# Weighted values with the values stationary: heads in pairs on two column groups of TensorE, in the local attention of a two-layer block

## The diff under test

The values become the stationary operand (128 keys by 64 channels) and the transposed probabilities the moving one (128 keys by 128 queries). Two heads go to the two halves of the columns, so the product comes out transposed, with channels on the partitions. The transposes of o (To) fall away; in their place the inverse sums are written out for each channel, transposed (Ti), copied to SBUF and multiplied with the transposed product. The split into float32r halves is made from SBUF by ScalarE and VectorE some steps later, and the output projection comes later in ORDER. The weighted values of two heads run together at every second step. The tables of k are negated, so that the scores are negative; the mask adds a large positive number, the minimum is taken in place of the maximum, and one instruction of VectorE scales by the norm of q and gives the minimum, which is the bias of the exponential. The separate product that gave minus_top is gone.

```diff
-    return np.stack([qk_scale * cos * decay, qk_scale * sin * decay, cos / decay, sin / decay]).astype(np.float32)
+    return np.stack([qk_scale * cos * decay, qk_scale * sin * decay, -cos / decay, -sin / decay]).astype(np.float32)
...
-    NEG = -1e30
+    BIG = 1e30
...
     ORDER = [(0, "Tq1"), (0, "Tk1"), (1, "q2"), (3, "v2"), (5, "k2"), (7, "q3"), (9, "Tq2"), (9, "k3"),
-             (11, "Tk2"), (15, "To0"), (17, "o0"), (17, "v3"), (18, "Tq3"), (18, "Tk3"), (22, "To1"),
-             (24, "Th0'"), (24, "o1"), (24, "Th1'"), (24, "Th2'"), (26, "Th3'"), (26, "q0'"), (28, "k0'"),
-             (30, "To2"), (31, "q1'"), (32, "o2"), (33, "Tq0'"), (33, "v0'"), (34, "Tk0'"), (37, "k1'"),
-             (38, "To3"), (38, "v1'"), (40, "o3")]
+             (11, "Tk2"), (12, "Ti0"), (15, "v3"), (18, "Tq3"), (18, "Tk3"), (19, "o0"), (20, "Ti1"),
+             (24, "Th0'"), (25, "Th1'"), (25, "Th2'"), (26, "Th3'"), (26, "q0'"), (27, "o1"), (28, "k0'"),
+             (28, "Ti2"), (31, "q1'"), (33, "Tq0'"), (33, "v0'"), (34, "Tk0'"), (35, "o2"), (36, "Ti3"),
+             (37, "k1'"), (38, "v1'"), (41, "o3")]
...
-        top, minus_top = sb("top", [P, 4]), sb("minus_top", [P, 4])
-        prob, probT = sb("prob", [P, 4, KEYS]), sb("probT", [P, 2, KEYS])
-        total, inverse = sb("total", [P, 2, HEADS]), sb("inverse", [P, 2, HEADS])
-        o = sb("o", [P, 2, D])
-        oT_hi, oT_lo = sb("oT_hi", [P, K, S], F32R), sb("oT_lo", [P, K, S], F32R)
+        low = sb("low", [P, 4])
+        prob, probT = sb("prob", [P, 4, KEYS]), sb("probT", [P, 4, KEYS])
+        total, inverse = sb("total", [P, 2, HEADS]), sb("inverse", [P, 2, D])
+        inverseT, oT = sb("inverseT", [P, 2, D]), sb("oT", [P, 2, D])
+        oT_hi, oT_lo = sb("oT_hi", [P, 2, K, P], F32R), sb("oT_lo", [P, 2, K, P], F32R)
...
-            pool.affine_select(out=own, in_=own, compare_op=ALU.is_ge, fill=NEG, base=0, pattern=[[-1, P]],
+            pool.affine_select(out=own, in_=own, compare_op=ALU.is_ge, fill=BIG, base=0, pattern=[[-1, P]],
...
-                elif kind == "To":
-                    pe.wait_ge(o_done, n * J + (j + 3))
+                elif kind == "Ti":
+                    pe.wait_ge(inverse_done, n * J + (j + 1))
                     for k in range(K):
-                        mm = pe.transpose(out[:, k * P:(k + 1) * P], o[:, j % 2, k * P:(k + 1) * P], ident[:, :])
+                        mm = pe.transpose(out[:, k * P:(k + 1) * P], inverse[:, j % 2, k * P:(k + 1) * P], ident[:, :])
                 else:
                     pe.wait_ge(w_lo_done, 4)
-                    wait_read(pe, order, f"To{j}", after)
-                    t = slice(j * P, (j + 1) * P)
+                    pe.wait_ge(oT_lo_done, n * J + (j + 3))
                     for k in range(K):
-                        mm = matmul3(pe, out[:, :], oT_hi[:, k, t], oT_lo[:, k, t], w_hi[:, 3, k, :], w_lo[:, 3, k, :],
+                        mm = matmul3(pe, out[:, :], oT_hi[:, j % 2, k, :], oT_lo[:, j % 2, k, :], w_hi[:, 3, k, :], w_lo[:, 3, k, :],
...
+                pe.wait_ge(probT_done[i % 2], n * (ITEMS // 2) + (i // 2 + 1))
                 for b in range(keys_of[i // HEADS] // P):
                     mm = pe.transpose(t_bank[i % 2][:, b * P:(b + 1) * P], prob[:, i % 4, b * P:(b + 1) * P], ident[:, :])
                 mm.then_inc(t_done, 1)
 
             def weighted_values(n, i):
-                q, h = i // HEADS, i % HEADS
-                if h == 0:
...
-                    pe.wait_ge(o_done, n * J + (q + 1))
-                pe.wait_ge(probT_done[i % 2], n * (ITEMS // 2) + (i // 2 + 1))
+                    pe.wait_ge(oT_done, n * J + (q + 1))
+                for e in range(2):
+                    pe.wait_ge(probT_done[e], n * (ITEMS // 2) + (i // 2 + 2))
                 blocks = keys_of[q] // P
                 for b in range(blocks):
-                    mm = pe.matmul(o_bank[q % 2][:, h * DH:(h + 1) * DH], probT[:, i % 2, b * P:(b + 1) * P],
-                                   v[:, q + 1 - blocks + b, h * DH:(h + 1) * DH], start=(b == 0), stop=(b == blocks - 1))
-                if h == HEADS - 1:
+                    for e in range(2):
+                        mm = pe.matmul(o_bank[q % 2][e * DH:(e + 1) * DH, m * P:(m + 1) * P],
+                                       v[:, q + 1 - blocks + b, (2 * m + e) * DH:(2 * m + e + 1) * DH],
+                                       probT[:, (i + e) % 4, b * P:(b + 1) * P], start=(b == 0), stop=(b == blocks - 1))
+                if m == K - 1:
                     mm.then_inc(o_sum_done, 1)
 
             def step(n, p, after):
@@ -865,8 +869,8 @@
                     if t < ITEMS and t % 2 == 0:
                         scores(n, t)
                         scores(n, t + 1)
-                    if LAG_PV <= t < ITEMS + LAG_PV:
-                        weighted_values(n, t - LAG_PV)
+                    if LAG_PV < t <= ITEMS + LAG_PV and t % 2 == 0:
+                        weighted_values(n, t - LAG_PV - 1)
                     if LAG_T <= t < ITEMS + LAG_T:
                         transposed_probs(n, t - LAG_T)
...
-                elif kind == "To":
-                    act.activation(oT_hi[:, :, tile], by_group, ACT.Copy).then_inc(oT_hi_done, 1)
+                elif kind == "Ti":
+                    act.wait_ge(oT_done, n * J + (j + 1))
+                    act.activation(inverseT[:, j % 2, :], src[:, :], ACT.Copy).then_inc(gen_free[g % 2], 1)
...
+            def split(n, q):
+
+                act.wait_ge(oT_done, n * J + (q + 3))
+                act.activation(oT_hi[:, q % 2, :, :], oT[:, q % 2, :].rearrange("p (k t) -> p k t", k=K), ACT.Copy)\
+                   .then_inc(oT_hi_done, 1)
...
-                act.wait_ge(minus_top_done, n * ITEMS + (i + 1))
-                act.activation(prob[:, i % 4, 0:N], score[:, i % 2, 0:N], ACT.Exp, bias=minus_top[:, i % 4:i % 4 + 1],
-                               scale=rnorm[:, q, h:h + 1], accum_out=total[:, q % 2, h:h + 1]).then_inc(prob_done, 1)
+                act.wait_ge(low_done, n * ITEMS + (i + 3))
+                act.activation(prob[:, i % 4, 0:N], score[:, i % 2, 0:N], ACT.Exp, bias=low[:, i % 4:i % 4 + 1],
+                               scale=-1.0, accum_out=total[:, q % 2, h:h + 1]).then_inc(prob_done, 1)
...
+                    if t > HEADS and t % HEADS == HEADS - 1:
+                        split(n, t // HEADS - 1)
...
-                elif kind == "To":
-                    dve.wait_ge(oT_hi_done, n * J + (j + 1))
-                    dve.tensor_tensor(oT_lo[:, :, tile], by_group, oT_hi[:, :, tile].bitcast(FP32), ALU.subtract)\
...
-                dve.tensor_tensor_reduce(score[:, i % 2, 0:N], s_bank[i % 2][:, 0:N], mask[:, KEYS - N:KEYS], 1.0, -3e38,
-                                         ALU.add, ALU.max, top[:, i % 4:i % 4 + 1]).then_inc(top_done, 1)
-                dve.wait_ge(top_done, n * ITEMS + (i + 3))
-                dve.scalar_tensor_tensor(out=minus_top[:, i % 4:i % 4 + 1], in0=top[:, i % 4:i % 4 + 1], scalar=-1.0,
-                                         in1=rnorm[:, q, h:h + 1], op0=ALU.mult, op1=ALU.mult).then_inc(minus_top_done, 1)
+                dve.tensor_tensor_reduce(score[:, i % 2, 0:N], s_bank[i % 2][:, 0:N], mask[:, KEYS - N:KEYS],
+                                         rnorm[:, q, h:h + 1], 3e38, ALU.add, ALU.min, low[:, i % 4:i % 4 + 1])\
+                   .then_inc(low_done, 1)
...
                 dve.wait_ge(prob_done, n * ITEMS + (HEADS * (q + 1) + 2))
-                dve.reciprocal(inverse[:, q % 2, :], total[:, q % 2, :]).then_inc(inverse_done, 1)
-                dve.wait_ge(inverse_done, n * J + (q + 1))
+                dve.reciprocal(inverse[:, q % 2, :].rearrange("p (h d) -> p h d", d=DH),
+                               total[:, q % 2, :].unsqueeze(2).to_broadcast([P, HEADS, DH])).then_inc(inverse_done, 1)
+
+            def scaled(n, q, after):
+
                 dve.wait_ge(o_sum_done, n * J + (q + 1))
-                dve.tensor_tensor(o[:, q % 2, :].rearrange("p (h d) -> p h d", d=DH),
-                                  o_bank[q % 2][:, :].rearrange("p (h d) -> p h d", d=DH),
-                                  inverse[:, q % 2, :].unsqueeze(2).to_broadcast([P, HEADS, DH]), ALU.mult).then_inc(o_done, 1)
+                wait_read(dve, n, f"Ti{q}", after)
+                dve.wait_ge(oT_lo_done, n * J + (q + 1))
+                dve.tensor_tensor(oT[:, q % 2, :], o_bank[q % 2][:, :], inverseT[:, q % 2, :], ALU.mult).then_inc(oT_done, 1)
+
+            def split(n, q):
+
+                dve.wait_ge(oT_hi_done, n * J + (q + 1))
+                dve.tensor_tensor(oT_lo[:, q % 2, :, :], oT[:, q % 2, :].rearrange("p (k t) -> p k t", k=K),
+                                  oT_hi[:, q % 2, :, :].bitcast(FP32), ALU.subtract).then_inc(oT_lo_done, 1)
...
-                    if t >= HEADS and t % HEADS == LAG_PV:
-                        finished(n, t // HEADS - 1)
```

(60 more changed lines are left out.)

## What the kernel has to compute

```python
h = shift_token(x)
q, k, v = split(h @ wqkv, 3)                  # 8 heads of 64
q = l2norm(q) * q_scale ; k = l2norm(k) * k_scale
q, k = rotary_xpos(q, k)                      # q times cos*decay, k times cos/decay, and so on
# window of 256 tokens, look back one window
sim  = einsum('bhwid,bhwjd->bhwij', q * 8, k)
mask = (i < j) | (i > j + 256) | (j == -1)
attn = softmax(where(mask, -big, sim))
o    = einsum('bhwij,bhwjd->bhwid', attn, v)
x = x + o @ wo
```

## Baseline

| | before |
|---|---|
| median of 3 runs | 3984.24 us |
| the profiled execution, its own time | 3974.55 us |
| span in the trace of that execution | 3972.7 us |
| TensorE busy, matmuls | 3698.5 us, 93% |
| TensorE busy, weight loads (overlap the matmuls) | 2876.3 us, 72% |
| VectorE busy | 1832.5 us, 46% |
| ScalarE busy | 1225.2 us, 31% |
| GpSimd busy | 864.3 us, 22% |
| weighted values, matmuls (L858), 2304 records | 355.4 us busy, mean 286 ns |
| weighted values, weight loads (L858), 2304 records | 325.8 us busy, mean 205 ns |
| scores, matmuls (L838), 1024 records | 267.2 us busy, mean 498 ns |
| transposes of the probabilities (L844), 1152 records | 229.3 us busy, mean 292 ns |
| mask and maximum on VectorE (L985), 512 | 231.0 us busy, mean 451 ns |
| exponentials on ScalarE (L912), 512 | 320.4 us busy, mean 626 ns |
| mean granted TensorE clock | 0.947 of full |

### Its profile

How to read it: one execution, slowest core, us unless ns; L and a number is a source line. 1 busy time by engine, 2 the same in 40 slices (tenths; PEclk the granted TensorE clock), 3 DMA queues, 4 the chain that set the end, 5 groups by cost and what they waited for, 6 DMA issues and landing times. The chain is left out here.

```text
span 3972.7 us, 53273 instructions
## 1 busy us (share of the span) xinstructions
PE 3698.5 (93%) x18464; PEld 2876.3 (72%) x18464; DVE 1832.5 (46%) x4210; ACT 1225.2 (31%) x2660; POOL 864.3 (22%) x750
## 2 busy tenths in 40 slices
PE   7999997999999996999999969999999789999998
PEld 5777775777777774777777757777777567777776
DVE  5555664555555544333333245555555443333332
ACT  3222333444444441111111134444444311112111
POOL 1111113333333325000000043333333250000000
PEclk9888998999999997999999989999999889999999
DMA  2110112000000004000000020000000131111111
GB/s 77 45 55 34 41 46 91 22 13 19 22 23 22 19 14 119 30 27 27 27 27 27 11 81 22 23 22 23 22 22 11 44 87 27 27 27 27 27 30 19
DMA packets 105979, 137.25 MB, mean 35 GB/s; under 512 B 21994, under 2 KB 50650, under 8 KB 105708
## 3 DMA queue, kind: packets, MB, share of 16 engines
q1 hardware_dynamic: 101100, 125.29, 9.6%
q0 software_dynamic: 4608, 8.39, 1.5%
HBM read 83.33 MB, written 50.33 MB: 34 GB/s over the span
## 5 line engine op out<-in xcount | busy, mean ns | idle before, releaser
L19 PE MATMUL up_mlp<-hT_hi_mlp,w_hi_mlp 128*128 128x512 f32 (+1 forms) x1408 | 561.9, 399 | 15.7 <-DVE hT_lo_mlp L1338 11.5
L20 PE MATMUL up_mlp<-hT_lo_mlp,w_hi_mlp 128*128 128x512 f32 (+1 forms) x1408 | 559.3, 397 | 0.0
L21 PE MATMUL up_mlp<-hT_hi_mlp,w_lo_mlp 128*128 128x512 f32 (+1 forms) x1408 | 559.0, 397 | 0.0
L1346 DVE SCALAR_TENSOR_TENSOR u_mlp<-up_mlp,b_col_mlp,gelu_mlp 128x512 f32<-128x512 f32 (+1 forms) x176 | 132.1, 751 | 881.9 <-ACT gelu_mlp L1289 881.9
L912 ACT ACTIVATE prob_att<-score_att,minus_top_att,rnorm_att 128x384 f32<-128x384 f32 (+2 forms) x512 | 320.4, 626 | 418.1 <-DVE minus_top_att L988 406.4
L1289 ACT ACTIVATE gelu_mlp<-up_mlp,b_col_mlp 128x512 f32<-128x512 f32 (+1 forms) x176 | 120.9, 687 | 1023.8 <-PE up_mlp L21 1023.7
L858 PEld LDWEIGHTS o_bank_att<-v_att,probT_att 128*128 128x128 f32 x2304 | 325.8, 205 | 115.1 <-issue 106.1
L19 PE MATMUL gen_att<-w_hi_att,hT_hi_att 128*128 128x512 f32 x768 | 324.0, 422 | 40.7 <-ACT raw_att L897 19.0
L858 PE MATMUL o_bank_att<-v_att,probT_att 128*128 128x64 f32 x2304 | 355.4, 286 | 0.1
L985 DVE CUSTOM_DVE_ANT_0 score_att<-s_bank_att,mask_att 128x384 f32<-128x384 f32 (+2 forms) x512 | 231.0, 451 | 263.5 <-PE s_bank_att L838 206.1
L753 POOL TENSOR_TENSOR rot_cos_att<-raw_att,tab_att 128x512 f32<-128x512 f32 x128 | 164.1, 1282 | 846.8 <-ACT raw_att L897 846.8
(11 more groups left out here) (149 smaller groups left out, 6349.1 us busy)
## 6 DMA issues: line engine op xcount, KB each, us to landing
z_att<-z SPq DMA_DIRECT2D x16, 1024.0 KB, 5.6
y<-z_att SPq DMA_DIRECT2D x64, 256.0 KB, 2.0
y_mlp<-y SPq DMA_DIRECT2D x16, 1024.0 KB
w_raw_mlp<-in_L_ffn_w_dram SPq DMA_DIRECT2D x60, 256.0 KB, 3.6
x_cross<-in_x_dram SPq DMA_DIRECT2D x8, 1024.0 KB, 5.7
out_dram<-x_cross SPq DMA_DIRECT2D x32, 256.0 KB, 2.1
z<-z_cross SPq DMA_DIRECT2D x32, 256.0 KB, 2.1
z<-y_mlp SPq DMA_DIRECT2D x32, 256.0 KB, 2.2
```

The costliest lines, as they stand in the source:

```text
L19: pe.matmul(out, lhs_hi, rhs_hi, start=first, stop=False)
L20: pe.matmul(out, lhs_hi, rhs_lo, start=False, stop=False)
L21: return pe.matmul(out, lhs_lo, rhs_hi, start=False, stop=last)
L1346: dve.scalar_tensor_tensor(out=u[0:r, :], in0=bank[pair_of(p, place(c, last))][0:r, :], scalar=b1_col[0:r, 0, c:c + 1], in1=gelu[0:r, :], ...
```

## Measured

Change in run time: +1.8%.

The changed kernel took 4049.15 us, median of 4 runs (4035.24 to 4067.31), against 3986.12 us for the kernel before in the same comparison (3978.24 to 3996.15): a ratio of 1.018, 95% interval 1.0146 to 1.0215. It is slower, by 63 us. The profiled execution took 4035.24 us, with a span of 4033.4 us.

A forecast was written before the change was run, and what follows sets the result against it. The prediction took TensorE to bound the local attention, busy 631.7 of the first layer's 678 us. Its sum was 3984 - 127 + 45 = 3902 us, with a range of 3850 to 3970 us.

The forecast's parts named there:

- wider reciprocals ... cost off the path: VectorE in local attention: wider reciprocals and one more 512-wide ScalarE copy in each of 64 tiles, given no cost.
- saving of 127 us: Weighted values on TensorE, both local attention layers: 2304 records at about 0.11 us, about 253 us, would halve.
- longer waits: TensorE's waits for both minima of a head pair, 13.3 us in a layer, would grow some 20 us a layer.
- a lowered clock: TensorE's clock in local attention: another 5 us lost.
- The overlap of the two column groups: Weighted values on TensorE: two heads' column groups run at once, as row groups do, halving 253 us.
- changing places of the operands: Weighted values: loading 64 columns and streaming 128 is by itself worth nothing; two streams in series cost the same 0.11 us.
- The step on the small product after each maximum: VectorE loses this product 512 times, so ScalarE's exponential comes earlier; it waited 174.3 us for it in one layer.

## Afterwards

### Why the prediction was wrong

The forecast was 3902 us; the changed kernel took 4049 us, slower by 63 us against the kernel before.

The main cause of the outcome is one instruction, which the forecast had seen and waved through as "wider reciprocals ... cost off the path": the reciprocal of the softmax sums, made over 512 columns with a broadcast input in place of 8. It takes 3.35 us where the old one took 0.195 us, 64 times, 214 us of VectorE. With the reciprocal made over 8 columns again and its result written out by a copy (0.20 + 0.43 us), and nothing else altered, the changed kernel took 3969 us, 80 us less, a ratio of 0.9982 (0.9959 to 1.0004) to the kernel before. With only the wide reciprocal put into the kernel before, that kernel took 4163 us, 182 us more. Two errors made this step: no duration was set for the wide form (the reciprocal of 8 columns took 0.195 us and the scaling of o, another operation over 512 columns, 0.69 us, and neither gives the price of a reciprocal over 512), and VectorE's idle time (it was busy for 368.7 of 678 us) was read as room. The average says nothing of a single long instruction in an in-order queue: what stands behind it can start up to 3.35 us late, ScalarE's queue stops for want of it, and TensorE stops for a bank that ScalarE or VectorE has yet to empty.

The stops are not the whole price. With the wide reciprocal in the kernel before, the two layers of local attention became 163 us longer: TensorE's idle time in them rose by 74 us and its busy time, for the same matmuls, by 89 us, while their granted clock fell from 0.93 and 0.94 to 0.90 and 0.88. In the changed kernel a stop of 1.93 us behind the reciprocal was followed by matmuls of the output projection that came 0.43 us apart, in place of 0.23 us, in a stretch with a granted clock of 0.72. With the narrow reciprocal in the changed kernel the two layers of local attention became 88 us shorter, 54 us by less idle time and 34 us by shorter busy time.

Of the reciprocal, the Trainium skill says in "VectorE: DVE Perf Modes", section "First, the fixed hardware budget", that the hardware does it as an iterated divide with a repeat count of 8. The traces agree in kind: the reciprocal of 128x512 took 3347 ns and a plain copy of the same size 427 ns, 7.8 times less.

Term by term, the forecast was a saving of 127 us, 40 us for longer waits and 5 us for a lowered clock. In the profiled executions the two layers of local attention took, in the changed kernel, 99 us less for the weighted values, 98 us more in idle time of TensorE and 76 us more in its other work, 75 us more in all (1695 to 1770 us). With the narrow reciprocal the same three are 101 us less, 44 us more and 44 us more, 13 us less in all. So apart from the reciprocal the longer waits were sized well, the saving was 26 us too large, and the last term, with 5 us, was the furthest off.

The overlap of the two column groups, on which the gain rested, is there, but it is not where most of the gain came from. The forecast was half of 253 us, from 0.11 us a record, all of it by the overlap. Counted from one start to the next at the full clock, a record went from 109 to 71 ns, not to 55; a pair of heads with three key blocks went from 1.34 to 0.81 us, not to 0.67. The forecast that changing places of the operands is by itself worth nothing was off: with the two heads' matmuls in turn rather than interleaved, a record took 87 ns and the pair 1.08 us, so half of the saving or more does not need the overlap, and that kernel was 35 us slower than the interleaved one. Whether that part comes from the operands or from the two heads standing together was not tried. The Trainium skill, "TensorE: Matmul & The Clock Gate", section "Measured speedup vs the span model", has 2.38 times for three column tiles of 32 and 512 moving columns; the traces here agree that column groups overlap, at 1.08 / 0.81 = 1.33 times for two groups of 64 and short float32 matmuls.

The longer waits were forecast at 40 us, and with the narrow reciprocal TensorE's idle time did grow by 42 us over the span (span less busy: 274.2 before, 3967.1 - 3651.3 = 315.8 then), so the size was right. Their place was so only in part. The wait for the minima of the scores, the one that was forecast, grew by 29 us (35.5 to 64.8 us over both layers; the 13.3 us a layer that the forecast started from were read up to 1330 us of the span, and the whole first layer had 17.8). A stall of about 2.5 us at each end of a sequence, where the last output projection waits for a split made behind the next sequence's work, grew by 37 us (3.1 to 39.9 us), and other waits became shorter. With that split made one step earlier the kernel took 3938 us, 31 us less, ratio 0.9891; its profile shows 9 us less idle time and 17 us less in the two layers of local attention, so it is not shown that the whole gain came by this wait.

The other work, for which only 5 us of a lowered clock were set down, took longer in the kernel with the narrow reciprocal too: 21 us in the projections of q, k and v, 9 us each in the output projection and the scores and 8 us in the transposes of the probabilities. The clock does not explain it as a whole, as the granted clock in the two layers was as high as before (0.93 and 0.94). Why this work takes longer in the new order stays open.

The step on the small product after each maximum was right on the engines and wrong on its worth. It went, and the exponential also became shorter (mean 536 ns, it was 626), but the pass over the scores became longer (506 ns, it was 451). The kernel before with this part alone took 3983.6 us, a ratio of 1.0005 (0.9988 to 1.0023): nothing, as ScalarE's wait of hundreds of us for VectorE was that of an engine which is not the limit.

What also stays open: why TensorE's wait for the minima went from 35.5 us to about 65 us over the span in each kernel with the new order and how much of it could be had back. In the kernel before, the scaled minimum alone took it to 50.3 us.

### What to carry to other kernels

An instruction's price goes by its own operation and width: before a small reciprocal is widened to save a broadcast later, look for a row of that operation at that width, or compute it narrow and copy it wide. An engine with a low busy share can still be the one that stops the kernel: ask of each new long instruction what stands behind it in its queue, and which banks stay full meanwhile. Price a stop of TensorE at more than its length, and look at the granted clock behind it. When work on the limiting engine is shortened or moved later, look at the ends of the loop, where there is nothing left to cover a chain through the other engines.

### What the runs showed of the hardware

- A reciprocal on VectorE took 196 ns for 128x8 and 3347 ns for 128x512, which is (3347 - 196) / 504 = 6.25 ns for each further column; a broadcast copy to 128x512 took 427 ns.
- With 64 reciprocals of 3.35 us added to VectorE's queue, the kernel before became 163 us longer in its two layers of local attention: 74 us of idle time of TensorE and 89 us in which the same matmuls took longer, with a granted clock of 0.90 and 0.88 in place of 0.93 and 0.94.
- Float32 matmuls with 128x64 stationary and 128 moving columns: twelve records took 0.81 us with two column groups in alternation and 1.08 us with the groups in turn; with 128x128 stationary and 64 moving columns, two heads took 0.72 + 0.62 us. From start to start at the full clock a record took 71, 87 and 109 ns interleaved, in turn and in the kernel before. The weight load of 64 columns took 137 ns (median), that of 128 columns 192.
- The exponential of ScalarE with a constant as its scale in place of a column of the tile took a mean of 535 in place of 626 ns, and about 90 ns less at each of the three widths (401 and 491 ns for 128 columns, 617 and 708 for 384). VectorE's pass over the scores took 512 ns as add-and-minimum with such a column as its scale and 451 ns as add-and-maximum with a constant, 60 ns more at each width.
